# Two of seven float32 pair chunks per step computed as three rounded passes in a recommendation kernel

## What was changed

Pair chunks 2 and 5 of steps 3 to 21 are split: ScalarE rounds the pairs to fp32r (`pairs_hi`) at positions 5 and 15, VectorE subtracts (`pairs_lo`) at 7 and 17, and TensorE sums three fp32r passes in place of one float32 matmul. The two w0 slices are rounded and split once, in step 0. The multiplies of pairs stand at other positions. To make room, `wt2_sb` lies in `x0_diag` and is loaded after the last use of that, and `wt1_context_raw` lies in `y_row`.

```diff
-MLP_LOADS = 12
+MLP_LOADS = 11
-AT_MULTIPLY = [2, 3, 5, 8, 11, 14, 17]
+AT_MULTIPLY = [1, 3, 4, 8, 11, 14, 18]
 AT_SUM = [7, 10, 13, 16, 19, 22, 25]
+SPLIT = [2, 5]
+AT_HIGH = [5, 15]
+AT_REST = [7, 17]
...
-        wt2_sb = sb("wt2_sb", [P, HIDDEN1 // P, HIDDEN2], f32)
+        wt2_sb = x0_diag[:, :, :, :].rearrange("p i t w -> p (i t w)")[
+            :, 0:HIDDEN1 // P * HIDDEN2].rearrange("p (k m) -> p k m", m=HIDDEN2)
...
+        def splits_to(s, k):
+            return (s - 3) * len(SPLIT) + k + 1
+        def is_split(s):
+            return not isinstance(s, int) or s > 2
...
+            sp.wait_ge(s_made, TILES)
+            sp.dma_start(wt2_sb, wt2).then_inc(wt2_loaded, 16)
...
+            def round_pairs(s, k):
+                c, width = SPLIT[k], tiles_of(s) * P
+                act.wait_ge(pairs_ready, (s - 1) * PAIR_CHUNKS + c + 1)
+                before = SPLIT[k - 1] + 1 if k else SPLIT[-1] + 1 - PAIR_CHUNKS
+                act.wait_ge(pairs_used, (s - 1) * PAIR_CHUNKS + before)
+                nc.scalar.activation(pairs_hi[:, 0:width], pairs[:, c % PAIR_BUFS, 0:width],
+                                     ACT.Copy).then_inc(pairs_hi_ready, 1)
...
+                            if at in AT_HIGH and is_split(s + 1):
+                                round_pairs(s + 1, AT_HIGH.index(at))
...
+            nc.scalar.activation(
+                w0_hi[:, :, :], w0[:, :].rearrange("p (c h) -> p c h", h=CROSS)[:, 2:6:3, :],
+                ACT.Copy).then_inc(w0_hi_ready, 1)
...
+            act.wait_ge(wt2_loaded, 16)
             nc.scalar.activation(wt2_hi, wt2_sb[:, :, :], ACT.Copy).then_inc(wt_hi_ready, 1)
...
+            def rest_of_pairs(s, k):
+                c, width = SPLIT[k], tiles_of(s) * P
+                dve.wait_ge(pairs_hi_ready, splits_to(s, k))
+                nc.vector.tensor_tensor(pairs_lo[:, 0:width], pairs[:, c % PAIR_BUFS, 0:width],
+                                        pairs_hi[:, 0:width],
+                                        ALU.subtract).then_inc(pairs_lo_ready, 1)
+            def rest_of_w0():
+                dve.wait_ge(w0_hi_ready, 1)
+                nc.vector.tensor_tensor(
+                    w0_lo[:, :, :], w0[:, :].rearrange("p (c h) -> p c h", h=CROSS)[:, 2:6:3, :],
+                    w0_hi[:, :, :], ALU.subtract).then_inc(w0_lo_ready, 1)
...
+                        if is_first(s) and at == AT_R0:
+                            rest_of_w0()
+                            if at in AT_REST and is_split(s + 1):
+                                rest_of_pairs(s + 1, AT_REST.index(at))
...
-                pe.wait_ge(pairs_ready, i + 1)
-                mm(out, w0[0:rows, w], pairs[0:rows, buf, 0:width], start=first,
-                   stop=final).then_inc(pairs_used, 1)
+                if c in SPLIT and is_split(s):
+                    k = SPLIT.index(c)
+                    pe.wait_ge(pairs_lo_ready, splits_to(s, k))
+                    hi, lo = pairs_hi[0:rows, 0:width], pairs_lo[0:rows, 0:width]
+                    mm(out, w0_hi[0:rows, k, :], hi, start=first, stop=False)
+                    mm(out, w0_lo[0:rows, k, :], hi, start=False, stop=False)
+                    mm(out, w0_hi[0:rows, k, :], lo, start=False, stop=final).then_inc(pairs_used, 1)
+                else:
+                    pe.wait_ge(pairs_ready, i + 1)
+                    if isinstance(s, int) and s == 2:
+                        pe.wait_ge(w0_lo_ready, 1)
+                    mm(out, w0[0:rows, w], pairs[0:rows, buf, 0:width], start=first,
+                       stop=final).then_inc(pairs_used, 1)
```

More of the change, by code:

```diff
@@ L166, in program @@
         pairs = sb("pairs", [GF, PAIR_BUFS, GROUPS * P], f32)
+        w0_hi = sb("w0_hi", [GF, len(SPLIT), CROSS], f32r)
+        w0_lo = sb("w0_lo", [GF, len(SPLIT), CROSS], f32r)
+        pairs_hi = sb("pairs_hi", [GF, GROUPS * P], f32r)
+        pairs_lo = sb("pairs_lo", [GF, GROUPS * P], f32r)
         w1_hi = sb("w1_hi", [P, FIELDS * CROSS], f32r)
@@ L179, in program @@
         wt1_sb = sb("wt1_sb", [P, 3, HIDDEN1], f32)
-        wt1_context_raw = sb("wt1_context_raw", [3 * CONTEXT, HIDDEN1], f32)
         wt1_context_parts = sb("wt1_context_parts", [3 * CONTEXT, HIDDEN1], f32r)
-        wt2_sb = sb("wt2_sb", [P, HIDDEN1 // P, HIDDEN2], f32)
         wt3_sb = sb("wt3_sb", [P, HIDDEN2 // P], f32)
@@ L200, in program @@
         y_row = sb("y_row", [P, BATCH], f32)
+        wt1_context_raw = y_row[0:3 * CONTEXT, :]
         with ExitStack() as until_rounded:
@@ L255, in program @@
         mlp_loaded = sem("mlp_loaded")
+        wt2_loaded = sem("wt2_loaded")
         w2_loaded = [sem(f"w2_loaded{i}") for i in range(len(W2_LOADS) - 1)]
@@ L274, in program @@
         w0_ready = sem("w0_ready")
+        w0_hi_ready, w0_lo_ready = sem("w0_hi_ready"), sem("w0_lo_ready")
+        pairs_hi_ready, pairs_lo_ready = sem("pairs_hi_ready"), sem("pairs_lo_ready")
         w1_hi_ready = sem("w1_hi_ready")
@@ L384, in load_later @@
             def load_later():
-                for dst, src in ((wt1_sb[:, :, :], wt1), (wt2_sb[:, :, :], wt2),
-                                 (wt3_sb[:, :], wt3), (bt1_sb[:, :], bt1), (bt2_sb[:, :], bt2),
+                for dst, src in ((wt1_sb[:, :, :], wt1), (wt3_sb[:, :], wt3), (bt1_sb[:, :], bt1), (bt2_sb[:, :], bt2),
                                  (w2_whole[:, :], w2[:, 0:W2_WHOLE * CROSS])):
```

## What the kernel has to compute

```python
def _L0_rec_ref(inputs, f0, f1, f2):      # B=512 here, 39 fields, D=16, 128 per layer
    x0 = xk = inputs
    outs = []
    for W in [f0, f1, f2]:
        b, f, d = x0.shape
        g = xk.shape[1]
        z = jnp.einsum('bfd,bgd->bfgd', x0, xk).reshape(b, f * g, d)
        cur = jnp.einsum('bpd,pm->bmd', z, W)
        outs.append(cur)
        xk = cur
    return jnp.sum(jnp.concatenate(outs, axis=1), axis=-1)

e = jnp.stack([tbl_i[ids[:, i]] for i in range(39)], axis=1)
z = _L0_rec_ref(e, L0_rec_f0, L0_rec_f1, L0_rec_f2)
h = jnp.concatenate([z, dense_ctx], axis=1)
h = jnp.maximum(h @ W_top1 + b_top1, 0.0)
h = jnp.maximum(h @ W_top2 + b_top2, 0.0)
y = h @ W_top3
```

## The kernel as it stood

| | before |
|---|---|
| time, median of 3 | 653.21 us (653.12 to 654.15) |
| profiled execution, its own time | 651.11 us |
| its span | 649.3 us |
| TensorE matmuls busy | 634.2 us (98%) |
| VectorE busy | 561.1 us (86%) |
| ScalarE busy | 545.8 us (84%) |
| GpSimd busy | 383.2 us (59%) |
| float32 pair sums of width 384 (x280 records) | 113.7 us |
| TensorE waiting for VectorE's pairs | 2.1 us in 2 waits |
| TensorE waiting for VectorE's accumulation | 1.2 us in 2 waits |
| granted TensorE clock | 1.0 |

### Profiler output for the unedited kernel

One profiled execution on the slowest core, in us unless ns is written; L12 is line 12 of the kernel. 1 busy time (PEld: TensorE's weight loads), 2 busy tenths in 40 slices (PEclk: granted clock), 3 DMA queues, 4 the chain that ended last, 5 costly groups with the idle time before them and its releaser, 6 DMA issues.

```text
span 649.3 us, 13324 instructions
## 1 busy us (share of the span) xinstructions
PE 634.2 (98%) x2676; PEld 486.9 (75%) x2676; DVE 561.1 (86%) x1415; ACT 545.8 (84%) x1904; POOL 383.2 (59%) x340
## 2 busy tenths in 40 slices
PE   6989999999999999999999999999999999999998
PEld 6766767777777777777777777777777777787675
DVE  3877988988989889898899988989889889898994
ACT  2867788998988989889899898998989989899872
POOL 6755697565665656656568665666655666333430
PEclk9999999999999999999999999999999999999999
DMA  7036222022030330312302113022130221201200
GB/s 229 15 101 176 48 94 100 13 92 82 23 97 11 91 99 8 96 24 79 100 9 94 46 58 99 12 91 56 48 98 11 91 83 23 95 5 42 92 2 0
DMA packets 29834, 42.77 MB, mean 66 GB/s; under 512 B 16791, under 2 KB 25500, under 8 KB 27345
## 3 DMA queue, kind: packets, MB, share of 16 engines
q1 hardware_dynamic: 24019, 41.18, 19.6%
q0 software_dynamic: 5664, 1.36, 2.2%
q10 hardware_dynamic: 130, 0.00, 0.0%
HBM read 39.24 MB, written 1.91 MB: 63 GB/s over the span
## 4 chain that ended last, share of the span: by engine, by line
PE 86%; issue 4%; POOL 4%; DVE 3%; ACT 2%; DMA 1%; POOLq 0%; DVEq 0%; ACTq 0%
PE y_ps L953 21%; PE y_ps L954 20%; PE y_ps L955 20%; PE x_ps L939 13%; PE s_ps L965 5%; POOL acc_g L490 2%; POOL gathered L480 1%; PE y_ps L1090 1%; ACT prod L598 1%; PE y_ps L1092 1%; PE y_ps L1091 1%; DMA S<-in_table,rows_sb 1%; PE y_ps L1097 1%; PE x_ps L1038 1%; DVE s_lo L891 1%
## 5 line engine op out<-in xcount | busy, mean ns | idle before, releaser
L598 ACT ACTIVATE prod<-y_ps,x_rows 128x128 f32<-128x128 f32 x1216 | 339.7, 396 | 49.3 <-PE y_ps L955 40.9
L953 PE MATMUL y_ps<-w_hi,x_hi 128*128 128x512 f32 (+1 forms) x640 | 308.7, 482 | 2.1 <-DVE acc_v L781 1.2
L490 POOL TENSOR_TENSOR acc_g<-acc_g,prod 128x512 f32<-128x512 f32 x126 | 171.8, 1363 | 167.7 <-ACT prod L598 166.4
L954 PE MATMUL y_ps<-w_lo,x_hi 128*128 128x512 f32 (+1 forms) x640 | 249.5, 390 | 0.0
L955 PE MATMUL y_ps<-w_hi,x_lo 128*128 128x512 f32 (+1 forms) x640 | 249.1, 389 | 0.0
L781 DVE SCALAR_TENSOR_TENSOR acc_v<-y_ps,x_rows,acc_v 128x128 f32<-128x128 f32 x768 | 215.2, 342 | 3.2 <-PE y_ps L955 0.7
L480 POOL DMA_INDIRECT gathered<-in_table,rows_now x168 | 183.4, 1092 | 55.2 <-issue 38.4
L788 DVE TENSOR_TENSOR acc_v<-acc_v,prod 128x512 f32<-128x512 f32 (+1 forms) x192 | 135.6, 706 | 52.2 <-ACT prod L598 51.5
L953 PEld LDWEIGHTS y_ps<-w_hi,x_hi 128*128 128x128 f32 x640 | 120.4, 188 | 45.4 <-DVE acc_v L781 2.1
L954 PEld LDWEIGHTS y_ps<-w_lo,x_hi 128*128 128x128 f32 x640 | 120.7, 189 | 39.8
L955 PEld LDWEIGHTS y_ps<-w_hi,x_lo 128*128 128x128 f32 x640 | 120.2, 188 | 25.6
(11 more groups left out here) (119 smaller groups left out, 311.2 us busy)
## 6 DMA issues: line engine op xcount, KB each, us to landing
x_shifted<-x_scratch SPq DMA_DIRECT2D x20, 1228.5 KB
x_rep<-x_scratch SPq DMA_DIRECT2D x21, 175.5 KB
x_diag<-x_rows SPq DMA_DIRECT2D x176, 7.5 KB
gathered<-in_table,rows_now POOLq DMA_INDIRECT x168
S<-in_w SPq DMA_DIRECT2D x6, 416.0 KB, 8.2
w_raw<-in_w SPq DMA_DIRECT2D x1, 1344.0 KB, 7.1
x_scratch<-gathered SPq DMA_DIRECT2D x21, 58.5 KB
wt_sb<-in_wt SPq DMA_DIRECT2D x1, 768.0 KB
```

Source lines behind the costliest of these rows:

```text
L490: nc.gpsimd.tensor_tensor(acc_g[:, tp, 0:width], acc_g[:, tp, 0:width], prod[:, SLOT[c], 0:width], ALU.add).then_inc(g_op, 1)
L598: last = nc.scalar.activation(into[:, i * CROSS:(i + 1) * CROSS], y_bank(c)[:, i * CROSS:(i + 1) * CROSS], ACT.Copy, scale=x0_rows[:, par, ...
L953: mm(y, hi, w1_hi[:, w], start=True, stop=False)
L954: mm(y, hi, w1_lo[:, w], start=False, stop=False)
```

## Forecast, written ahead of the run

TensorE was taken to bound the kernel where the change acts: 653.2 us, less 4.5 for the three passes, plus 0.5 for banks freed late, gave 649.2 us, with a range of 647.8 to 652.6.

## Measured

The edit cost 2.5% of the run time.

The changed kernel takes 668.01 us (median of 4, 666.37 to 674.72) against 653.16 us: 1.0251 times as long, 95% interval 1.0217 to 1.0286. It is 2.5% slower.

What follows compares the result with a forecast made beforehand.

Steps and rivals of the forecast that it cites:

- TensorE bounds the kernel before: Where the change acts, TensorE is busy 27.50 us in a window of about one step; its waits total under 7 us.
- Its three passes save about 0.125 us a chunk: TensorE's split pair chunks: 0.64 us falls to 0.51 to 0.52; 36 full chunks in steps 3 to 21 gain 4.5 us.
- The roundings and subtractions cost 0.54 and 0.55 us: Two added roundings on ScalarE and two subtractions on VectorE per step, 1.1 us a step on each engine.
- Both engines have about 3 us to spare in a step: VectorE and ScalarE, with 2.8 and 3.2 us spare against 1.1 us added, were to stay below TensorE.
- that price of 0.5 us: Taken off the gain because the first subtraction, at chunk 7 on gapless VectorE, frees some banks late.
- The strongest way to the other side: VectorE lags one subtraction more each step, TensorE waits for the bank: 10.4 us lost, about 659 us; slower overall 0.08.

## Looking back

### Why the prediction was wrong

**The cause of the loss.** Steps are measured here from one transpose of gathered rows on TensorE to the next. From the fourth such step on, 17 of them, called the steady steps below, took 26.69 or 26.70 us each before. The changed kernel takes 668 us instead of 653 because the load of the next step's pair inputs lands too late, and VectorE, which works in order, holds everything behind it. With six of the seven parts of the shifted inputs left out of that load and nothing else changed, the kernel takes 646.17 us, 0.7% less than before, and its steady steps 26.46 us (two of them 26.65). The room for the load, from its issue after the last multiply to the next first multiply, was 13.9 us before and is 8.7 us after, while in the steady steps the load takes 8.8 to 10.7 us where it is seen to be waited for, which is in 13 of the 17.

**Three things eat the room.** The first multiply stands a chunk earlier and the last a chunk later; the added rounding and subtraction stand among the multiplies, one subtraction right ahead of the last; and GpSimd's addition stretches that multiply from 0.55 to 1.23 us. With the positions alone the room is 10.8 us, the steady steps stay at 26.7 us and the kernel takes 655.2 us. With the passes and the positions and no added roundings or subtractions the room is 10.2 to 11.5 us, most often 10.6, and the kernel takes 653.07 us. With everything but GpSimd's long additions it is 9.55 us, and the kernel takes 647.38 us. With all of it the room is 8.7 us, and the steady steps take 11.6 us more in sum than before, and 15.6 us more than the 17 x 26.46 that they could take. With any one of the three taken out VectorE does not wait for the load in the steady steps; the positions take the largest part of the room.

**How a late load becomes TensorE's time.** In one step of the changed kernel VectorE waits 2.08 us for the load, so that the accumulation behind it ends late; TensorE waits 1.47 us for that accumulation to free its bank, and the step takes 28.68 us. ScalarE stands 3.58 us idle before its rounding, which needs the third multiply, but that wait ends at 206.54, after TensorE has long started again. Timelines of VectorE, ScalarE and TensorE:

```profile
202.98 1.12 DVE L829 SCALAR_TENSOR_TENSOR acc_v<-y_ps,x_rows,acc_v 128x128 f32<-128x128 f32 x4
...
206.54 0.53 ACT L582 ACTIVATE pairs_hi<-pairs 117x384 fp32r<-117x384 f32 x1 [3.58 <-DVE pairs L742]
...
204.16 0.50 PE L1015 MATMUL y_ps<-w_hi,x_hi 128*128 128x512 f32 x1 [1.47 <-DVE acc_v L829]
```

The accumulation at 202.98 needs nothing of the load. It starts late only because the multiply, moved from position 2 to 1, now stands in front of it. TensorE starts again at 204.16, just after it ends at 204.10. In the steady steps the length goes with VectorE's wait for the load: 26.46 to 26.53 us without one, 28.60 to 28.70 us where it is 1.3 us or more.

**The single worst stall** is in the step just ahead of the steady ones, 33.29 us long against 28.54 before. VectorE's line, TensorE's line with the next passes, and the row of the window from 80 to 100 us (length, busy time of PE, PEld, DVE, ACT and POOL, granted clock, DMA):

```profile
91.64 0.99 DVE L742 TENSOR_TENSOR pairs<-x_rep,x_shifted 117x384 f32<-117x384 f32 x1 [2.92 <-DMA x_shifted<-x_scratch]
...
93.73 0.80 PE L1015 MATMUL y_ps<-w_hi,x_hi 128*128 128x512 f32 x1 [4.50 <-DVE acc_v L829]
94.33 0.63 PE L1016 MATMUL y_ps<-w_lo,x_hi 128*128 128x512 f32 x1
94.75 0.63 PE L1017 MATMUL y_ps<-w_hi,x_lo 128*128 128x512 f32 x1
...
80.00:100.00 20.00, 15.50 (x58) 11.76 (x57) 14.72 (x40) 12.99 (x48) 13.26 (x11) 0.83 0.27 79
```

After 4.5 us idle the passes stand 0.42 us apart instead of 0.23, in a stretch (80 to 100 us) whose granted clock is 0.83, that is, part of it at 1.2 instead of 2.4 GHz. Here the load is issued 0.9 us later than before (81.73 against 80.79 us) and lands at about 91.6 us; before, VectorE did the accumulation first, reached the multiply at 90.04 us and found the load landed.

**Step by step, what the prediction said:**

- TensorE bounds the kernel before and waits for VectorE or ScalarE under 7 us in all. Right in the main; by the view of waits it is 8.6 us in 11 waits, none of them in the steady steps.
- Its three passes save about 0.125 us a chunk, 0.25 a step. Right: undisturbed steps fell from 26.69 to 26.46 us, 0.23 a step or 0.115 a chunk.
- The roundings and subtractions cost 0.54 and 0.55 us. Right: 0.53 and 0.56.
- Both engines have about 3 us to spare in a step, so they stay below TensorE at a price of 0.5 us in all. As a sum over the step this holds: with all the added work and a short load the steps take 26.46 us. As a forecast of the time it failed, since spare time over a step says nothing on where a given operation stands.
- The failed step is that price of 0.5 us, taken for some banks freed late. It was a guess that no row gave, and it left out the moved multiplies altogether: what they do to the load of the pair inputs was put at nothing. In its place stood 15.6 us in the steady steps and 4.75 us in the step ahead of them. The trace of before had what it takes to see this. Its one wait for the load, 1.9 us long, shows how long a load can take, 10.5 us from its issue (SyncE's and VectorE's timelines):

```profile
52.55 0.90 SPq L413 DMA_DIRECT2D x_rep<-x_scratch  x1
...
63.02 0.57 DVE L707 TENSOR_TENSOR pairs<-x_rep,x_shifted 117x384 f32<-117x384 f32 x1 [1.93 <-DMA x_shifted<-x_scratch]
```

With 13.9 us of room in the steady steps, that leaves 3.4 us to spare, and the new positions alone took 3.0 us of it.

- The strongest way to the other side, a bank freed later by one subtraction each step for 659 us, had the right last link and the wrong cause. Where they stand, the subtractions cost nothing while the load is early: with the short load the steps take 26.46 us.

**What the rival explanations came to.** ScalarE's waits for the pairs are the largest number among the waits added (62.2 us) and are not the cause: with the short load ScalarE still idles 39.4 us ahead of its roundings from 110 us on, against 56.7 us in the changed kernel, and the kernel takes 646.17 us. With the roundings and one subtraction moved later these waits are nearly gone and the kernel takes 672.47 us, but there TensorE waits for the late subtraction, so that run alone would not tell. The positions alone account for 0.4%. Putting first and last multiply back cures the load in the steady steps and still leaves 661.49 us, as the last multiply then meets GpSimd's work and takes 2.26 us in about every second step (seven of the 17 steady ones take 27.6 to 27.7 us); with GpSimd's additions cut to 8 columns as well it takes 646.89 us.

**What stays open.** TensorE's listed waits in the steady steps add up to 7.8 us, half of the 15.6; the rest was read from the step lengths only. The load took between 8.8 and 10.7 us in the steady steps of one and the same execution, and at most about 9.6 us with GpSimd's additions cut; no run here shows why, and so the effect of those additions on the room and on the load itself are not separated. No run gave the load a second buffer. The first steps differ between kernels by 2 to 4 us, also where their code there is the same, and no run here separates that. The runs with the short load or the short additions reach the steady steps sooner than before or as soon (112.7 to 114.2 us into the span against 114.3), so of their gain only about 17 x 0.23 = 4 us is the three passes' in the steady steps.

### What to carry to other kernels

Before moving an operation, ask which transfers start after it and which must have landed before it, and measure the room between the two against the longest time that the trace shows for the transfer (here 13.9 us against 10.5, so that 3.4 us were to spend); a single-buffered load makes first use and last use of the buffer one budget. Spare time of an engine over a step does not protect an operation that stands in order behind a wait. And the largest wait in a list may be a follower: shorten the suspected transfer alone and see whether the time goes.

### What the runs showed of the hardware

VectorE's multiply of pairs, with both inputs in SBUF, and GpSimd's addition, with both of its inputs there, hold each other up. The 117x384 multiply takes 0.55 us alone, and mostly 0.67, 0.94, 1.23, 1.55 or 2.26 us when it is held. In the changed kernel every multiply that was held ended 0.4 us after an addition did. In other overlaps the multiply kept its 0.55 us and the addition took 2.0 us instead of 1.3. One of each, from the timelines of GpSimd and VectorE of the changed kernel:

```profile
294.76 2.00 POOL L510 TENSOR_TENSOR acc_g<-acc_g,prod 128x512 f32<-128x512 f32 x1 [2.66 <-ACT prod L627]
...
295.06 0.55 DVE L742 TENSOR_TENSOR pairs<-x_rep,x_shifted 117x384 f32<-117x384 f32 x1
...
298.95 1.30 POOL L510 TENSOR_TENSOR acc_g<-acc_g,prod 128x512 f32<-128x512 f32 x1
...
299.44 1.23 DVE L742 TENSOR_TENSOR pairs<-x_rep,x_shifted 117x384 f32<-117x384 f32 x1
```

With GpSimd's additions cut to 8 columns, the longest multiply in the whole run is 0.561 us, though all 168 gathers are still there. VectorE's accumulation out of PSUM is not stretched: its mean is 342 ns before and after, while the mean of GpSimd's addition went from 1363 to 1551 ns. The Trainium skill, page "SBUF — State Buffer", section "Who interferes with whom", says that a VectorE instruction with two SBUF inputs contends with a GpSimd instruction that reads SBUF, and calls the ports that the two engines share an exclusive lock. The traces agree for the additions (1.23 us against 0.55, ending just after GpSimd's addition); by the short additions, the gathers alone stretch nothing. The multiplies of 2.26 us began half a microsecond ahead of the addition that they outlasted, and what held them in that half is not shown.
